# Decoder layer on one core: four indicator rows move from ScalarE to GpSimd, and the steps around them are reordered

**Profile.** How to read it: one execution, slowest core, us unless ns; L and a number is a source line. 1 busy time by engine, 2 the same in 40 slices (tenths; PEclk the granted TensorE clock), 3 DMA queues, 4 the chain that set the end, 5 groups by cost and what they waited for, 6 DMA issues and landing times.

```text
span 1325.0 us, 19347 instructions
## 1 busy us (share of the span) xinstructions
PE 1254.7 (95%) x7665; PEld 934.0 (70%) x7665; DVE 926.7 (70%) x1435; ACT 642.8 (49%) x961; POOL 229.1 (17%) x269
## 2 busy tenths in 40 slices
PE   8776789998999999999999999999999999999997
PEld 6333566676555555568878888888888888888886
DVE  6989868877989998677667565646556556465657
ACT  6799843374578888854243333323323233233233
POOL 5547840005134342110000000000000000000000
PEclk9778999999999999999999999999999999999999
DMA  8655110027222222130000121101102011010001
GB/s 224 152 117 127 32 30 8 2 80 211 95 55 58 66 59 69 33 96 17 18 17 1 33 80 41 48 8 48 40 17 72 16 41 48 8 48 8 1 17 49
DMA packets 44939, 72.59 MB, mean 55 GB/s; under 512 B 10064, under 2 KB 27136, under 8 KB 44848
## 3 DMA queue, kind: packets, MB, share of 16 engines
q1 hardware_dynamic: 39664, 60.45, 16.8%
q0 software_dynamic: 3648, 10.09, 2.6%
q10 hardware_dynamic: 1536, 0.81, 0.2%
HBM read 43.73 MB, written 10.55 MB: 41 GB/s over the span
## 4 chain that ended last, share of the span: by engine, by line
PE 53%; DVE 2%; ACT 0%; issue 0%; ACTq 0%; DVEq 0%
PE PS L2567 26%; PE PS L2580 25%; PE PS L2330 1%; PE PS L114 0%; PE PS L2593 0%; PE PS L2311 0%; PE PS L2344 0%; DVE OT_all L2728 0%; DVE r_st L2406 0%; DVE r_on L2423 0%; DVE r_on L2403 0%; PE PS L2605 0%; DVE X L2415 0%; DVE x_mid L2719 0%; ACT X L2689 0%
## 5 line engine op out<-in xcount | busy, mean ns | idle before, releaser
L2650 ACT ACTIVATE x_g<-PS,x_bias 128x512 f32<-128x512 f32 x256 | 175.9, 687 | 493.1 <-PE PS L2567 493.0
L2567 PE MATMUL PS<-x_h,x_w 128*128 128x512 f32 x1536 | 398.6, 395 | 0.0
L2580 PE MATMUL PS<-x_mid,x_w 128*128 128x512 f32 x1488 | 384.0, 393 | 1.2 <-DVE x_w L2302 1.2
L2567 PEld LDWEIGHTS PS<-x_h,x_w 128*128 128x128 f32 x1536 | 286.1, 188 | 64.5
L2580 PEld LDWEIGHTS PS<-x_mid,x_w 128*128 128x128 f32 x1488 | 279.4, 188 | 65.8 <-DVE x_w L2302 1.6
L2719 DVE CAST x_mid<-x_g 128x512 fp32r<-128x512 f32 x256 | 109.3, 427 | 267.5 <-ACT x_g L2650 267.2
L2169 DVE TENSOR_REDUCE a_M<-PS 128x2 f32<-128x1024 f32 (+1 forms) x144 | 173.1, 1224 | 22.2 <-PE PS L1866 16.0
L2721 DVE TENSOR_TENSOR x_mid<-x_g,x_mid 128x512 fp32r<-128x512 f32 x256 | 177.3, 692 | 8.8
L2107 ACT ACTIVATE f_parts<-PS 128x512 f32<-128x512 f32 x224 | 120.8, 601 | 35.7 <-PE PS L1920 24.9
L2547 POOL DMA_DIRECT2D x_wb<-route_w x31 | 16.8, 542 | 475.7 <-DVE OT_all L2728 450.0
L234 POOL TENSOR_TENSOR qh<-qh,QT 128x1024 f32<-128x1024 f32 x32 | 75.6, 2371 | 53.2 <-DVE qh L535 45.1
(11 more groups left out here) (392 smaller groups left out, 1544.5 us busy)
## 6 DMA issues: line engine op xcount, KB each, us to landing
vring<-vT SPq DMA_DIRECT2D x32, 512.0 KB, 4.3
x_raw<-L_ffn_e_w SPq DMA_DIRECT2D x32, 512.0 KB, 3.8
qk_parts<-f_parts SPq DMA_DIRECT2D x16, 512.0 KB, 3.6
x_wb<-route_w POOLq DMA_DIRECT2D x31, 256.0 KB, 3.4
aQ<-qk_parts SPq DMA_DIRECT2D x96, 64.0 KB, 2.5
aK<-qk_parts SPq DMA_DIRECT2D x60, 64.0 KB, 2.8
X<-x SPq DMA_DIRECT2D x4, 512.0 KB, 7.2
aK<-qk_parts SPq DMA_DIRECT2D x36, 48.0 KB, 2.0
```

What stands on the lines that cost most here:

```text
L2567: last = e.matmul(PS[:, f % 2, :], w1[n % 2][u][:, kt, f * P:(f + 1) * P], self.rows(v, k)[:, kt, :], start=m == 0 and kt == 0, stop=m == ...
L2580: last = e.matmul(PS[:, 2 + 2 * (it % 2) + d, :], w2[n % 2][v][:, f, d * P:(d + 1) * P], mid[u][:, f % RM, :], start=f == 0 and m == 0, st ...
L2650: e.activation(g[s % RG][:, :], PS[:, f % 2, :], ACT.Gelu, bias=b1[:, n, f:f + 1]).then_inc(A.sem, 1)
```

**Starting point.**

| | before |
|---|---|
| median of 3 runs | 1326.71 us (1323.84 to 1327.64) |
| profiled execution: time, span | 1326.71 us, span 1325.0 us |
| busy over the span: PE, DVE, ACT, POOL | 95%, 70%, 49%, 17% |
| 100 to 150 us: PE, DVE, ACT, POOL | 35.34, 47.43, 46.60, 39.94 us of 50 |
| granted TensorE clock, 100 to 150 us | 0.83 |

**Reference program.**

```python
def step(h, inp):                                  # gated linear attention, over t
    qt, kt, vt, gt = inp
    h = h * exp(gt)[..., None] + kt[..., None] * vt[..., None, :]
    return h, einsum('bhk,bhkv->bhv', qt * scale, h)
o = o * rsqrt(mean(o * o, -1) + EPS) * gnw * silu(g)
x = layernorm(x + o.reshape(B, T, D) @ Wo)

c_sel = (ctx @ W_kv_down.T)[b, indices]            # cross attention
k, v = split(c_sel @ W_kv_up.T)
x = layernorm(x + softmax(q . k * SCALE, over the selected) @ v @ W_out.T)

a = causal_attention(_ln(x)) @ Wo + bo + x         # block, 8 experts, top 2
x = layernorm(x + moe(_ln(a)) + a)
```

**Modification.** Four of the 64 sign rows (n = 11, 19, 27, 35) are made on GpSimd after its outputs 4, 7, 10 and 15, as (index >= context number) - 0.5, and enter the counts with doubled weights (`win2`, made before already). The other edits are of order within an engine. VectorE: the two reciprocals go to jj = 24 and 25, the low part of the query weights to 26, the first row statistics from 30 to 29; the reciprocal deviation, the low keys and the value blocks go from behind the loop to jj = 30, ahead of the last scan; the statistics of the second block come from the next block into this one. GpSimd: the two gated products follow outputs 23 and 24 (before: 24 and 27). TensorE: counts stand earlier, the second output projection is done ahead of `c_turn`, and `c_q` follows `sums(7)`. ScalarE: signs and copies are interleaved anew.

```diff
--- before.py
+++ after.py
@@ -213,7 +213,7 @@
 
         s_vt, s_hi, s_kv, s_h, s_qh, s_s, s_o, s_t, s_tok, s_sg, s_cnt = (
             self.sem("gs_" + n) for n in ("vt", "hi", "kv", "h", "qh", "s", "o", "t", "tok", "sg", "cnt"))
-        s_fin, s_gate = self.sem("gs_fin"), self.sem("gs_gate")
+        s_fin, s_hot, s_gate = self.sem("gs_fin"), self.sem("gs_hot"), self.sem("gs_gate")
         self.s_row = self.sem("gs_row")
         VR = 4
         s_vb = [self.sem(f"gs_vb{n}") for n in range(VR)]
@@ -225,7 +225,9 @@
         vt_banks = lambda n: 4 if n else 0
         bank_of = lambda q: 6 if q == NQ - 1 else 4
 
-        of_scalar = range
+        pooled = (11, 19, 27, 35)
+        of_scalar = lambda first, last: [n for n in range(first, last) if n not in pooled]
+        of_pool = lambda last: [n for n in pooled if n < last]
         PASSES = ((0, 0), (1, 0), (0, 1))
         def output(e, jj):
             e.wait_ge(s_h, jj + 1)
@@ -267,14 +269,21 @@
                 e.dma_start(self.Wo[:, :, :], a["L0_attn_Wo"].rearrange("(k p) n -> p k n", p=P)).then_inc(s_wo, 16)
                 for h in range(P // HD):
                     e.dma_start(gnw[h * HD:(h + 1) * HD, :], a["L0_attn_gnw"].rearrange("(p o) -> p o", o=1)).then_inc(s_wo, 16)
+                def indicator(n):
+                    e.wait_ge(s_cnt, (n - RS) // 4 + 1)
+                    e.tensor_scalar(hot[:, n % RS, :], self.idxT[:, :], float(context(n)), 0.5, ALU.is_ge, ALU.subtract).then_inc(s_hot, 1)
                 def keys_lo(b, g):
                     e.tensor_tensor(self.cK[1][:, b, g, :, :], keys_of(1, b, g).unsqueeze(1).broadcast_to((P, HG, NCTX)),
                                     self.m16[:, :].unsqueeze(2).broadcast_to((P, HG, NCTX)), ALU.mult).then_inc(self.s_kblk, 1)
                 for jj in range(NJ):
                     output(e, jj)
-                    if jj == 24:
+                    if jj in (4, 7, 10, 15):
+                        if jj == 4:
+                            e.wait_ge(A.sem, A.at("idx"))
+                        indicator(pooled[(4, 7, 10, 15).index(jj)])
+                    elif jj == 23:
                         self.out_gated_pool(e, 0, s_gate)
-                    elif jj == 27:
+                    elif jj == 24:
                         self.out_gated_pool(e, 1, s_gate)
                     elif jj == 30:
                         self.out_rows_pool(e, 0, self.s_row)
@@ -347,11 +356,13 @@
                 def counts(u):
 
                     e.wait_ge(s_sg, len(of_scalar(0, min(4 * u + 4, NCTX + 1))))
+                    if of_pool(4 * u + 4):
+                        e.wait_ge(s_hot, len(of_pool(4 * u + 4)))
                     for b in range(2):
                         cols = slice(b * BLK, (b + 1) * BLK)
                         for k in range(4 if u < 16 else 0):
                             n = 4 * u + k
-                            w = self.win[:, 16 - u:48 - u] if u else self.win[:, 64:96]
+                            w = self.win2[:, 16 - u:48 - u] if n in pooled else self.win[:, 16 - u:48 - u] if u else self.win[:, 64:96]
                             last = e.matmul(PS[32 * k:32 * k + 32, 6 + b, :], w, hot[:, n % RS, cols], start=u == 0, stop=False, skip_group_check=True)
                         for k in range(1, 4) if u == 0 else (4,) if u == 16 else ():
                             last = e.matmul(PS[32 * k - 32:32 * k, 6 + b, :], self.win[:, 96:128], hot[:, (4 * u + k % 4) % RS, cols],
@@ -434,8 +445,8 @@
                 counts(9)
                 e.wait_ge(A.sem, A.at("G2"))
                 sums(4)
+                counts(10)
                 turn(4)
-                counts(10)
                 e.wait_ge(s_tok, 10)
                 output_gates(3, 4)
                 counts(11)
@@ -443,6 +454,7 @@
                 e.wait_ge(self.s_cw, 16 * 5)
                 weights_turned(self.wq, 4)
                 weights_turned(self.wout, 5).then_inc(S.sem, 1)
+                counts(12)
                 e.wait_ge(A.sem, A.at("wqo"))
                 e.wait_ge(self.VC.sem, self.VC.at("Wlo"))
                 for r in range(4):
@@ -451,7 +463,6 @@
                     for k in range(KD):
                         last = e.transpose(PS[:, 5, (KD * x + k) * P:(KD * x + k + 1) * P], src[:, 0, k * P:(k + 1) * P], ident[:, :])
                 last.then_inc(S.sem, 1)
-                counts(12)
                 e.wait_ge(A.sem, A.at("udc"))
                 sums(5)
                 turn(5)
@@ -459,17 +470,18 @@
                 for kt in range(KD):
                     last = e.matmul(PS[:, 4, 0:P], downT[:, kt, :], ctxT[:, kt, :], start=kt == 0, stop=kt == KD - 1)
                 last.then_inc(S.sem, 1)
+                counts(13)
                 e.wait_ge(A.sem, A.at("ckv"))
                 self.out_turn_pooled(e, 0, SB, s_gate)
-                counts(13)
+                counts(14)
                 e.wait_ge(A.sem, A.at("wo"))
                 self.out_product(e, 0, SB, (0, 1))
+                counts(15)
                 self.out_product(e, 0, SB, (2, 3))
-                counts(14)
+                counts(16)
                 e.wait_ge(self.OA[0].sem, self.OA[0].at("y"))
                 sums(6)
                 turn(6)
-                counts(15)
                 e.wait_ge(s_tok, 14)
                 for g in range(KD):
                     e.matmul(PS[:, 5, g * P:(g + 1) * P], upT[:, g * P:(g + 1) * P], ckv, start=True, stop=True)
@@ -477,7 +489,6 @@
                     last = e.matmul(PS[:, 4, b * D:(b + 1) * D], ckv2[:, b, :, :].rearrange("p a c -> p (a c)"), upT[:, D:2 * D],
                                     start=True, stop=True)
                 last.then_inc(S.sem, 1)
-                counts(16)
                 e.wait_ge(s_fin, 1)
                 for t in range(T // P):
                     last = e.transpose(PS[:, 6 + t // 4, (t % 4) * P:(t % 4 + 1) * P], self.cntT[:, t * P:(t + 1) * P], ident[:, :])
@@ -485,14 +496,14 @@
                 e.wait_ge(A.sem, A.at("khi"))
                 e.wait_ge(V.sem, V.at("keys"))
                 self.out_turn_pooled(e, 1, SB, s_gate)
+                self.out_product(e, 1, SB, (0, 1))
+                self.out_product(e, 1, SB, (2, 3))
                 e.wait_ge(self.s_row, 1)
                 e.wait_ge(s_h, NJ)
                 self.c_turn(e, 0)
-                self.out_product(e, 1, SB, (0, 1))
-                self.c_q(e, 0, 2)
                 e.wait_ge(self.VL.sem, self.VL.at("none"))
                 sums(7)
-                self.out_product(e, 1, SB, (2, 3))
+                self.c_q(e, 0, 2)
                 turn(7)
 
                 for _ in range(5):
@@ -579,22 +590,26 @@
                     elif jj == 21:
                         self.out_means(e, 1)
                     elif jj == 24:
+                        self.out_reciprocal(e, 0)
+                    elif jj == 25:
+                        self.out_reciprocal(e, 1)
+                    elif jj == 26:
                         e.wait_ge(A.sem, A.at("wqo"))
                         flat_w = lambda x: x.rearrange("p k n -> p (k n)")
                         e.tensor_tensor(flat_w(W[1][:, :, :]), PS[:, 4, :], flat_w(W[0][:, :, :]).bitcast(F32), ALU.subtract).then_inc(VC.sem, 1)
-                        self.out_reciprocal(e, 0)
-                        self.out_reciprocal(e, 1)
                     elif jj == 30:
+                        self.out_rstd(e, 0)
+                        e.wait_ge(A.sem, A.at("khi"))
+                        e.tensor_tensor(kT[1].bitcast(F32R), PS[:, 5, 0:2 * P], kT[0], ALU.subtract).then_inc(V.sem, 1)
+                        e.wait_ge(self.C.sem, self.C.at("half_b"))
+                        for b in range(B):
+                            last = e.tensor_tensor(Vblk[:, b, :, :, :].rearrange("p a c d -> p a (c d)"),
+                                                   PS[:, 4, b * D:(b + 1) * D].rearrange("p (a n) -> p a n", a=H // 2),
+                                                   self.half[:, :, :].rearrange("p c d -> p (c d)").unsqueeze(1).broadcast_to((P, H // 2, 2 * HD)), ALU.mult)
+                        last.then_inc(V.sem, 1)
+                    elif jj == 29:
                         self.out_stats_stored(e, 0)
-                self.out_rstd(e, 0)
-                e.wait_ge(A.sem, A.at("khi"))
-                e.tensor_tensor(kT[1].bitcast(F32R), PS[:, 5, 0:2 * P], kT[0], ALU.subtract).then_inc(V.sem, 1)
-                e.wait_ge(self.C.sem, self.C.at("half_b"))
-                for b in range(B):
-                    last = e.tensor_tensor(Vblk[:, b, :, :, :].rearrange("p a c d -> p a (c d)"),
-                                           PS[:, 4, b * D:(b + 1) * D].rearrange("p (a n) -> p a n", a=H // 2),
-                                           self.half[:, :, :].rearrange("p c d -> p (c d)").unsqueeze(1).broadcast_to((P, H // 2, 2 * HD)), ALU.mult)
-                last.then_inc(V.sem, 1)
+
```

(28 more changed lines are left out.)

**Predicted.** Up to about 173 us the front block was taken as bound by nearly full VectorE and ScalarE. Last scan +14, tail -6 gave +8 us; about 1 us back in the next block left +7: 1333 us, range 1323 to 1339.

**Outcome.** Slower: a run takes 1.0% more time than it did.

| | before | after |
|---|---|---|
| median of 4 runs | 1327.18 us (1323.84 to 1327.80) | 1340.45 us (1338.90 to 1342.21) |
| ratio, 95% interval | | 1.0105 [1.0083, 1.0129] |
| profiled execution: time, span | 1326.71, 1325.0 us | 1336.39, 1334.6 us |
| first operation behind the front block (memset of `aug`) | 173.41 us | 181.79 us |

The changed kernel is slower by about 1%: by 13.3 us of median (1340.45 - 1327.18), by 9.7 us in the profiled pair (1336.39 - 1326.71). Of the latter 8.4 us (181.79 - 173.41) are there when the front block ends.

What follows compares the result with a forecast made beforehand.

Steps and rivals of the forecast that it cites:

- The gain of the signs: Front block: four signs leaving ScalarE free it by 4.5 us, so scans from number 16 run about 4 us earlier.
- The late weights: Front block: query weights' low part ends near 132 us; ScalarE waits some 10 us, scan 27 starts about 2 us later.
- the strongest other way: Front block: ScalarE's 4.5 us lead carries through, late weights fall into slack, shorter tail adds 2 to 3 us: 1320 us.
- The late store: Front block, store of first rows: ends near 158 us instead of 148.8; VectorE, asking one scan earlier, waits some 9 us.
- The tail: End of front block: last scan ends about 14 us later, tail behind it about 6 us shorter, sum +8 us.
- The sum behind the block: Behind the front block: about 1 us comes back as statistics leave VectorE, making +8 us into +7; expert matrix products untouched.
- the term of -1 us: Next block: statistics are gone from VectorE there, so about 1 us comes back.

**Why the prediction had the direction right and the size wrong.**

**Measured outcome and main cause.** The changed kernel takes 1340.45 us against 1327.18, ratio 1.0105 [1.0083, 1.0129]. Two changes in the order of work make the loss: the query weights' low part comes later on VectorE, and the first output projection comes behind the counts on TensorE. With the low part of the query weights put back from scan 26 to scan 24, the ratio falls to 1.0062 [1.0046, 1.0079]; with, in addition, the first output projection, the counts and signs around it in their old order, it falls to 1.0006 [0.9993, 1.0019]. The first change alone, in the kernel before, gives 1.0070 [1.0055, 1.0085]. The four sign rows on GpSimd alone gain: 0.9983 [0.9967, 0.9999].

**The gain of the signs: right.** The prediction let scans from number 16 on run about 4 us earlier, since ScalarE's lead removes VectorE's waits of 2.88 and 1.50 us. Scan 16 started at 87.95 instead of 91.97 us, scan 24 at 119.18 instead of 124.19.

**The late weights: right, in nearly every number.** It had the weights end near 132 us, ScalarE waiting some 10 us, and scan 27 about 2 us later than before. Measured: 131.25 us, 10.37 us, and 138.05 against 136.44 us. The chain is one of program order: TensorE's transposes wait for the weights, the head sums stand behind the transposes and use the PSUM banks that both occupy, scan 27 needs the slot that those sums free. The states for these sums were ready at 120.25 us, and TensorE sat idle for 10.59 us up to 131.40 us. With the weights alone moved late in the kernel before, the block ended 7.1 us later (180.50 against 173.41 us), so the strongest other way, in which they fall into slack, is ruled out.

**The late store: near in time, one of its causes wrong.** The prediction had it near 158 us and a wait of VectorE of some 9 us. It named three causes: ScalarE comes late, it stores behind seven signs instead of five, and VectorE asks one scan earlier. The store ended at 156.49 us, with a wait of 7.55 us. Counted from the start of scan 27, VectorE asks after 10.9 us instead of 14.6, and the store ends after 18.4 us instead of 12.4. The earlier asking, 3.7 us, was right. The other two causes don't explain the later store: with the weights back in place ScalarE was 8 us earlier, VectorE some 7 us, and the wait was still 7.49 us; and with the store moved ahead of the last three signs it was 7.41 us. For 3.4 us of it (18.4 to 15.0), what held it was TensorE, where the projection had moved behind the counts of signs 56 to 59 and its second half behind those of 60 to 63: matmuls that wait for ScalarE's signs stood ahead of matmuls whose input was ready, and TensorE idled 3.86 us for signs before it began the projection. The Trainium skill, "PSUM — Partial Sum Buffer", section "Engine vs sequencer instructions", says that matmuls start and complete in program order; the trace agrees, as the projection began at 147.56 us, behind the counts, with its input there at 144.89. With the projection ahead of the counts again, the store ended 15.0 us after the start of scan 27, the wait was 4.15 us and the time 7 us lower (1333.94 to 1326.86). With the statistics behind scan 30 again as well, no wait for the store was left.

**The tail: right in its sum, by luck in part.** The last scan was to end about 14 us later and the tail behind it to be 6 us shorter, +8 for the block. Measured: it starts and ends 12.2 us later (start 164.96 against 152.77), the tail is 3.8 us shorter, and the block ends 8.4 us later. Two misses of about 2 us cancel.

**The sum behind the block: the step that failed.** The prediction took 1 us off, because a set of statistics leaves the next block's VectorE, and stopped at +7 us. None came back: the last row statistics of the cross attention start at 309.53 us against 301.08, still 8.45 us apart. And the stretch behind them was taken as unchanged. From there to the first cast of the self attention (351.73 and 341.78 us) the changed kernel took 42.20 us against 40.70, with the granted clock at 0.92 and 0.91 for 20 us where before it was 1.00. Such dips aren't peculiar to the slower kernels: with the weights and the projection put back (ratio 1.0006) the clock was 0.66 between 310 and 320 us. So the term of -1 us measured +1.3 us in the profiled pair, 9.7 us apart in all. In the timed runs it is about +5 us, an estimate that takes the 8.4 us of the block from the 13.3 us of the medians.

Within one kernel the time goes with the mean granted clock of the run: the changed kernel took 1342.21 us at 0.975, 1341.63 and 1339.26 at 0.977, 1338.90 at 0.979, and in the profiled run 1336.39 at 0.981; the kernel before took 1329.41 us at 0.977 and 1325.50 at 0.984. Between the kernels the mean says little, as it holds the low clock of the block too: of the profiled pair, the slower kernel has the higher mean (0.981 against 0.979). Where in the timed runs the clock was lower can't be told, as only the profiled ones have a trace. In the traces, the stretch behind the block (span less end of the block) takes 1151.6 us in the kernel before, 1152.8 us in the changed one, and 1153.7 to 1157.0 us in the six other kernels that were run. The trace of the kernel before is the shortest of all eight there, so a shift read from it alone comes out too small. That the clock makes these differences is likely and wasn't tested by itself. The mis-sized sum is thus: +7 us predicted, +9.7 us in the profiled pair, +13.3 us by the medians.

**What stays open.** The gain of the four sign rows, 1.7 in a thousand, isn't visible in the kernel with the weights, projection, counts and store put back (1.0006), nor with VectorE's last steps put back too (1.0016). What eats it is likely in the rest of the reordering; no run isolates it. The projection, the counts and the store were put back together, and their shares weren't measured apart. Of the 7 us that this gave by the medians, the traces show 2.4 us in the block. Nor was it isolated what keeps the store 2.7 us later, counted from scan 27, than in the kernel before (15.0 against 12.4 us).

**What to carry to other kernels.**

When an operation is moved later on one engine, list who waits for it on each other engine, and what ready work stands behind that wait in the same queue: here a 0.68 us subtraction, moved two scans later, held up TensorE for 10.59 us. Work that waits for a slow producer should not be put ahead of work whose input is ready. A shift read from one trace is that of one execution: here the stretch behind the block, nearly the same in all kernels, took 1151.6 to 1157.0 us in eight traces, so don't trust such a sum to a microsecond.

**What the runs showed of the hardware.**

The same sign row costs three times as much on GpSimd as on ScalarE. From the answer for the tile `c_hot` of the changed kernel (duration in ns: least, median, greatest; first and last start):

```profile
...
L691 ACT ACTIVATE c_hot<-c_idxT,c_cid x61: 1103/1139/1162, 25.9 to 151.0; 128x1024 bf16<-128x1024 bf16 x61
...
L274 POOL TENSOR_SCALAR c_hot<-c_idxT x4: 3627/3628/3664, 48.4 to 92.6; 128x1024 bf16<-128x1024 bf16 x4
```

3.63 us against 1.14 us, though one bf16 input of 1024 is read in both. GpSimd had the time, and VectorE's scans kept 2.29 us beside it.

VectorE's log-sigmoid, with both inputs in SBUF, took 2.27 us where it had taken 1.23 us. GpSimd was idle then in the kernel before; after the change it was multiplying until 83.31 us, and VectorE's operation, begun at 82.12, ended 1.08 us after that. The other traces show the same pattern. Where it began 0.3 us before the end of GpSimd's multiplication (weights back) it took 1.37 us, where it began 1.2 us before (only the signs moved) 2.28 us, and in all six traces in which the two overlap it ended 1.08 or 1.09 us after GpSimd's. So it looks as if VectorE's operation waits for GpSimd's end instead of sharing a rate. With the weights back, GpSimd's next multiplication, beside it, took 3.35 us instead of 2.36. The Trainium skill, "GPSIMD Engine Reference", section "8. Key points", says that GpSimd shares its SBUF interfaces with VectorE, with contention where VectorE has two SBUF inputs; the trace agrees, 2.27 us against 1.23.
